# More unread products behind two tiles of the fill, and the exponential's table loaded in the fill

**Profile.** How to read it: one execution, slowest core, us unless ns; L and a number is a source line. 1 busy time by engine, 2 the same in 40 slices (tenths; PEclk the granted TensorE clock), 3 DMA queues, 4 the chain that set the end, 5 groups by cost and what they waited for, 6 DMA issues and landing times.

```text
span 761.6 us, 17121 instructions
## 1 busy us (share of the span) xinstructions
PE 722.8 (95%) x6751; PEld 237.2 (31%) x6753; DVE 717.2 (94%) x813; ACT 641.3 (84%) x1224; POOL 352.2 (46%) x467
## 2 busy tenths in 40 slices
PE   2799998999999999999999999999999999999997
PEld 1455522323222323222323222223232223232343
DVE  6999998899999999999999999999999999999953
ACT  2677712899999999999999999999999999999983
POOL 3142297346363636373727272728281818180100
PEclk9899996899999999999999999999999999999998
DMA  6124311002020202020202220202022202020331
GB/s 159 44 81 121 97 33 43 3 4 72 4 72 4 73 4 73 5 71 5 71 5 71 60 71 5 72 4 71 5 71 60 72 5 70 5 71 5 85 99 56
DMA packets 43952, 38.09 MB, mean 50 GB/s; under 512 B 20224, under 2 KB 36240, under 8 KB 43872
## 3 DMA queue, kind: packets, MB, share of 16 engines
q1 hardware_dynamic: 43872, 37.00, 17.7%
HBM read 20.14 MB, written 16.79 MB: 48 GB/s over the span
## 4 chain that ended last, share of the span: by engine, by line
DVE 71%; PE 25%; issue 2%; ACT 1%; DMA 1%; DVEq 0%
DVE mx L800 58%; PE obank L1223 9%; PE mxbank L1141 8%; PE bank L1192 3%; PE bank L1176 2%; DVE late L741 1%; DVE probs L722 1%; DVE h_all L749 1%; PE mxbank L1258 1%; DVE probs L263 1%; DVE stats L623 1%; DVE late L263 1%; DVE probs L727 1%; DVE amax_h L762 1%; DVE amax L254 1%
## 5 line engine op out<-in xcount | busy, mean ns | idle before, releaser
L800 DVE TENSOR_REDUCE mx<-mxbank 128x1 f32<-128x1024 f32 x512 | 584.4, 1210 | 14.1 <-PE mxbank L1141 11.8
L1004 ACT ACTIVATE probs<-bank 128x512 f32<-128x512 f32 x1013 | 547.5, 598 | 18.0 <-PE bank L1176 8.6
L1223 PE MATMUL obank<-probs,v_g 128*32 128x256 f32 (+1 forms) x4000 | 322.2, 397 | 0.0
L1141 PE MATMUL mxbank<-kst,qst 48*128 48x512 bf16 x1024 | 311.5, 385 | 8.1 <-DVE mx L800 8.1
L1176 PE MATMUL bank<-qst,kst 51*128 51x512 bf16 x1013 | 308.0, 384 | 0.8 <-ACT probs L1004 0.7
L1223 PEld LDWEIGHTS obank<-probs,v_g 128*32 128x32 f32 x4000 | 80.6, 108 | 203.3 <-issue 115.0
L568 POOL TENSOR_TENSOR mrow<-mxT,zero 128x32 bf16<-128x32 f32 x32 | 8.1, 252 | 280.6 <-DVE mxT L808 280.6
L1141 PEld LDWEIGHTS mxbank<-kst,qst 48*128 48x128 bf16 x1024 | 56.9, 94 | 209.7 <-DVE mx L800 160.9
L473 POOL TENSOR_SCALAR late<-late 128x704 f32<-128x704 f32 x96 | 72.7, 781 | 2.7
L1176 PEld LDWEIGHTS bank<-qst,kst 51*128 51x128 bf16 x1013 | 57.8, 94 | 18.4 <-ACT probs L1004 16.9
L286 POOL TENSOR_TENSOR qk_p<-late,qk_p 128x512 bf16<-128x512 f32 x16 | 21.3, 1355 | 53.7 <-DVE probs L270 53.6
(11 more groups left out here) (136 smaller groups left out, 518.6 us busy)
## 6 DMA issues: line engine op xcount, KB each, us to landing
stacks_dram<-qk_p SPq DMA_DIRECT2D x48, 128.0 KB
o_dram<-o_e SPq DMA_DIRECT2D x15, 256.0 KB, 2.6
o_dram<-o_e SPq DMA_DIRECT2D x15, 224.0 KB, 5.3
qst<-stacks_dram SPq DMA_DIRECT2D x32, 96.0 KB
kst<-stacks_dram SPq DMA_DIRECT2D x32, 96.0 KB
x_all<-in_x SPq DMA_DIRECT2D x4, 512.0 KB, 5.5
qst<-stacks_dram SPq DMA_DIRECT2D x32, 64.0 KB
kst<-stacks_dram SPq DMA_DIRECT2D x32, 64.0 KB
```

The lines of the kernel that those rows point to most:

```text
L800: nc.vector.tensor_reduce(mx[:, half, col:col + 1], mxbank[n % 2][:, :], AX_X, ALU.max).then_inc(max_read, 1)
L1004: nc.scalar.activation(probs[:, slot(G, s), order(G, s)[j], :], ring(G, e)[:, :], ACT.Exp, scale=SCALE).then_inc(probs_ready, 1)
L1141: m = nc.tensor.matmul(mxbank[n % 2][:, s * 512:(s + 1) * 512], qst[64 * p:64 * p + KROWS, par, i, half, t * P:(t + 1) * P], kst[64 * p:64 ...
L1223: m = nc.tensor.matmul(obank[32 * k:32 * k + 32, cols], v_g[:, par, i:i + 2, :].rearrange("p a b -> p (a b)"), probs[:, slot(G, s), k, col ...
```

**Starting point.**

- median of 3 runs: 764.47 us (763.97 to 765.03)
- the profiled execution: 763.43 us, span 761.6 us
- PE busy: 722.8 us, 95%
- DVE (VectorE) busy: 717.2 us, 94%
- ACT (ScalarE) busy: 641.3 us, 84%
- POOL (GpSimd) busy: 352.2 us, 46%
- chain that ended last: DVE 71%, PE 25%, issue 2%, ACT 1%, DMA 1%
- largest lines of the chain: DVE mx L800 58%, PE obank L1223 9%, PE mxbank L1141 8%

**Reference program.**

```python
# x: (4, 1024, 128), 16 heads of size 8, FFN width 352
xn = layernorm(x)
qkv = xn @ W_qkv.T + b_qkv                      # q, k, v per head
att = softmax(einsum('bthd,bshd->bhts', q, k) / sqrt(8))
att_v = einsum('bhts,bshd->bthd', att, v).reshape(B, T, C)
attn = att_v @ W_out.T + b_out
q4 = fp4_quant_dequant                          # blocks of 16 along the last dimension
gate, up = q4(xn) @ q4(w_gate).T, q4(xn) @ q4(w_up).T
ffn = q4(silu(gate) * up) @ q4(w_down).T
out = x + attn + ffn
```

**Modification.** A dictionary names two tiles of the fill behind which more unread products are made: four more behind tile 17 and two more behind tile 19. ScalarE computes one exponential of a 128x1 column, into a tile that nobody reads, after its last SiLU of the chunks and ahead of its first copy of turned activations.

```diff
 KEEP = 2
+
+MORE = {17: 4, 19: 2}
...
         o_e = sb("o_e", [P, 2, 512], F32)
+        idle = sb("idle", [P, 1], F32)
...
+            act.wait_ge(init_ok, 1)
+            nc.scalar.activation(idle[:, :], zero32[:, 0:1], ACT.Exp)
             for n in range(2):
                 act.wait_ge(first_turned, n + 1)
                 nc.scalar.activation(hqT[:, n, :], bank[1 + n][:, 0:3 * P], ACT.Copy).then_inc(first_copied, 1)
...
                 elif n > CT:
 
-                    for i in range(KEEP):
+                    for i in range(KEEP + MORE.get(n, 0)):
                         nc.tensor.matmul(bank[0][:, :], qk_p[:, 0, 0, 0, 0:P], qk_p[:, 0, 1, 0, :], start=True, stop=True)
```

**Effect.** Change in run time: -0.94%.

The changed kernel took 757.20 us (median of 5 executions) against 763.97 us for the kernel before in the same session: a ratio of 0.9906, 95% interval 0.9878 to 0.9935. One of the five executions after the change, 769.11 us at a lower mean clock, was in a slower state and is left out of the ratio; the other four took 756.63 to 758.88 us. Measured again in another session, with eight executions after and 13 before, the ratio was 0.9935 (0.9913 to 0.9957); the intervals overlap, and the second one has the predicted ratio (759.7 over 764.47 us, 0.9938) in it.

The account below looks back on a forecast made before the run. VectorE's maxima set the pace, idling 6.0 us for TensorE's half-clock scores; less 0.36 and about 0.6 us remaining, about 5.0 us is gained. 764.5 - 5.0 = 759.5 us, put at 759.7 for a little given back; range 758.3 to 763.9.

Parts of the forecast that it names:

- the stand of 1.20 us behind tile 17: Fill, before tile 18: TensorE's standing time lowers its clock; four more products fill 1.07 of 1.20 us, keeping it at 1.00.
- the products behind tile 19: Fill: two more products take 0.53 us against a 0.27 us gap; the next scores shift about 0.3 us, unseen by busy VectorE.
- both stands: Fill: TensorE stands for 1.20 us and then 0.27 us; this standing time is taken to lower the clock to 0.50.
- the 0.27 us of the forecast: Added products in the fill: each costs about 0.27 us at full clock.
- the table load: Before ScalarE's first exponential: a 1.28 us load inside the same idle time, worth 0.7 us alone.
- strongest rival: Clock falls anyway, earlier or behind short gaps before first scores; tile 19's products cost 0.5 us each; about 764.8 us; no separate chance.
- The sum of 5.0 us: Half-speed stretch: VectorE regains 6.0 us of idle time less what remains at full clock, so about 5.0 us.
- VectorE's 6.0 us of idle time: Half-speed stretch after the fill: VectorE idles 6.0 us for TensorE's scores, regained except for what remains at full clock.
- The 0.36 us: Behind the first FFN job: 0.36 us of VectorE's idle time remains at full clock.
- The 0.6 us: Start of the first group: about 0.6 us of VectorE's idle time remains at full clock.
- the lead carries to the end: After the fill: the earlier start lasts to the kernel's end, since VectorE idles little afterwards; a little may be given back.
- The range: Whole kernel: 758.3 to 763.9 us around a predicted 759.7 us.

**Why the direction and mechanism were right and the size too small.**

The main cause of the gain is that TensorE's clock no longer falls between the fill (the tiles of row scores ahead of attention) and the first group. Before, from 121.5 to 138.4 us, it ran at 1.2 GHz (granted 0.50), and VectorE, which sets the pace, idled 5.5 us for its scores there; after, the clock is 1.00, VectorE does the same 14 maxima in 16.1 instead of 22.3 us, and the end comes 6.2 us earlier in the profiled pair. The mechanism of the forecast was right; what failed is the size of its terms.

- **That the stand of 1.20 us behind tile 17 is what lowers the clock: right, as a matter of most executions.** With that stand left in, and the table loaded early, the profiled clock was 0.50 again and the kernel took 763.08 us. With it cut to 0.77 us by two products, or to 0.34 us by four, the clock stayed and the kernels took 757.97 and 758.08 us. It is not certain in each execution: with the stand left in, one of ten took 757.70 us. Nor do the runs tell whether the length of the one stand counts or the sum of all the stands near it. The Trainium skill, "TensorE: Matmul & The Clock Gate", section "What's actually happening", says that the gate follows how busy the array has been recently and that its timing does not start with the kernel. The fall to 0.50 behind a stand and the scatter between executions of one kernel fit that, but no run here tests it.
- **That the products behind tile 19 cost nothing and that both stands had their part: half right.** They cost nothing at full clock. But they weren't needed: without them the stand of 0.27 us was there, the clock stayed, and the kernel took 758.08 us; the time from the first to the last transposition of maxima was 597.01 instead of 597.09 us. Before the change the clock had already fallen by about 121.15 us, ahead of this short stand. A product was also cheaper than the 0.27 us of the forecast: six in a row took 1.47 us where two took 0.60 us, so 0.22 us each, and four of them left 0.34 us of the stand, not 0.13 us.
- **That the table load lies inside the same idle time and is worth 0.7 us alone: roughly right alone, too small in company.** Alone it took 0.4 us off the time from the first to the last transposition of maxima (602.99 to 602.63 us), and the kernel's time can't be told from that before (a ratio of 0.9971, 0.9942 to 1.0001). With the products and without the early load, TensorE stood for 1.20 us for the first exponential, the clock fell there instead, and the kernel took 760.39 us: in the whole change the early load is worth 3.0 us between these two transpositions. So a fall at the start of the first group, which the prediction named as its strongest rival, does happen, though behind the load's stand and not behind the short gaps that the rival had in mind, and at 760.39 us, not at its 764.8 us; the early load is what keeps it away. The load lasted 1.28 us in every trace, and the exponential followed it at once, at 131.66 us behind a load from 130.37 us. The Trainium skill, "ScalarE: Activation LUTs", section "What ACT_TABLE_LOAD costs", has the same 1283 ns; the drain that it adds for a switch is not to be seen in this trace.
- **The sum of 5.0 us: the step that failed.** It took VectorE's 6.0 us of idle time and subtracted 0.36 us that would remain behind the first FFN job and about 0.6 us that would remain at the start of the first group. The 0.36 us was right (0.33 us is still there). The 0.6 us was too much: VectorE idled 0.13 us at that start. A term was missing: a maximum that follows another at once starts about 1.15 us behind it, where one that was waited for takes 1.22 us, so the 14 of them, at 22.3 us before and 16.1 us after, gain 0.6 us more than their idle time. And in the profiled pair the end got another 0.4 us closer behind the last transposition (41.97 to 41.56 us). That lies in the last products of the kernel: they began 5.8 us earlier (751.50 instead of 757.29 us), and ran at a lower clock before than after. The rows show it, before and then after; the third number from their end is the clock. This part is luck: with the whole change traced again the same stretch took 42.06 us. The terms add up: 5.0 + 0.5 + 0.6 us, less 0.1 us by which the fill began later, are the 6.0 us of lead at the first FFN job; 0.2 us of it were lost in the groups and 0.4 us gained at the end, so 6.2 us against 5.0 predicted.

```profile
756.00:761.60 5.60, 2.11 (x9) 1.52 (x8) 1.96 (x4) 0.00 (x0) 0.00 (x0) 0.50 0.16 47
...
750.00:755.40 5.40, 1.73 (x11) 1.24 (x10) 2.17 (x4) 0.00 (x0) 0.00 (x0) 0.69 0.17 49
```

- **That the lead carries to the end: right.** 6.0 us at the first FFN job, 5.8 us at the last transposition of maxima.
- **The range.** Its lower end, 758.3 us, allowed 1.2 us of gain beyond the sum, counted from a median of 764.47 us. The mis-sized terms took 1.2 us of it in the profiled pair. The rest is scatter: the profiled execution before took 763.43 us, 1.0 us less than the median that the forecast counted from, and the same change took 757.20 us in one session and 758.60 us in another, a gain of 6.8 and of 5.2 us.

What stays open: why the stand of 1.20 us lowers the clock in most executions and, by their times, spares it in a few; whether its length counts or the sum of the stands around it; and why two products behind tile 19 alone, which leave that stand in place, gave six executions of nine below 761.1 us.

**What to carry to other kernels.**

Where TensorE waits for something and its granted clock drops right after, price the stretch by what the engine that sets the pace idles in it, not by the length of the stand: 1.20 us of standing cost about 6 us here. Look for the next stand behind it at once, because with the first one filled the clock fell at the second, and of the two cures the six products alone gave half of the gain (2.9 of 5.9 us from the first to the last transposition of maxima), the early load alone 0.4 us. Cutting the stand to 0.77 us with two unread products was as good as filling it.

**What had not been expected of the hardware.**

The granted clock went to 0.50 close to a stand of TensorE of only 1.20 us, in two places: before tile 18 of the fill, and for the first exponential in the kernel without the early load. In the second place it fell during the stand, by an estimate from the mean of 0.68 over 128 to 130 us at about 128.7 us; in the first about 2 us behind the stand's end, with TensorE at work again. A stand of 0.77 us next to one of 0.27 us did not lower it. How long the low clock lasts differs as well: in the first place it was back at 1.00 only at about 138.4 us, some 17 us later, in the second by 136 us, some 7 us later, though TensorE was busy for nearly all of both (16.1 of 16.9 us from 121.5 to 138.4 us before the change, 6.00 of 6.00 us from 130 to 136 us without the early load). And the clock's falls vary between executions of one program: the kernel before had mean clocks of 0.978 to 0.992, with times from 765.7 down to 760.1 us, and two executions of 772.4 us at 0.968.
